# An eight-core transformer block: the score maxima with queries split 69 + 128, row-tiled products, and no padded copy of k

### Which function is being tuned?

```python
# tokens: x (128, 3, 224, 224) -> 196 patches of 768 values -> D = 256, one class token ahead: T = 197
h = tok(x) @ W.T + b;  h = concat(cls, h)
# attention on layernorm(h), H = 16 heads of 16 values, per head:
q_n = rms_norm(up(down(xh))) ; q = concat(q_n, q_n @ W_QR.T)       # 16 + 64 values
k_n = rms_norm(up(down(xh))) ; k = concat(k_n, xh @ W_KR.T)
scores = (q @ k.T) * HD ** -0.5
causal = triu(full((T, T), -inf), k=1)
attn = softmax(scores + causal)                                   # subtracts the maximum of each query
h = h + concat_heads((attn @ v) @ W_O.T)
# three cycles of a small gated feed-forward network on layernorm(h)
h = h + ffn(layernorm(h))
```

### What was edited?

The queries are split 69 + 128 in place of 128 + 69. The first 69 queries meet the first 70 keys; the last 128 queries meet all 198 keys. All these products contract over the 64 rows of one head, straight from `qT` and `kT`, so `kZ`, its memset and its DMA go away. The masks change shape with them. The four maxima over 128 x 512 and eight over 69 x 396 of an image become four over 69 x 280 and eight over 128 x 396. The order on TensorE and VectorE changes too: the last four head pairs' first part now comes behind both context products and waits for all six maxima of the first half, the fourth group of second halves waits for a maximum of the second half, and VectorE normalises the input of a later image (`hn_apply`) ahead of all maxima of the second half.

```diff
@@ -95,8 +95,8 @@
         w1_low = sb("w1_low", [P, FT, F1], F32R)
         ident_r = sb("ident_r", [P, P], F32R)
-        mask0 = sb("mask0", [P, 4, P], BF16)
-        mask1 = sb("mask1", [P, 2, E1], BF16)
+        mask0 = sb("mask0", [P, 4, E1], BF16)
+        mask1 = sb("mask1", [P, 2, P], BF16)
         rms_eps = sb("rms_eps", [P, 1])
         power = sb("power", [P, 2 * H])
@@ -208,9 +207,8 @@
         SETS = ((0, 1, 2), (3, 4, 5))
-        SBANK = (6, 7, 0, 1, 2, 3, 1, 0, 2, 3, 1, 5)
-
-        MAX_OF = (2, 4, 5, 6, 7)
+        FBANK = ((6, 1), (1, 3))
+        HBANK = ((7, 0), (2, 3), (0, 2), (1, 5))
         W = (6, 7)
         KB = (3, 4, 1, 5)
@@ -384,11 +381,11 @@
             sp.wait_ge(s_cp, N_CP)
             sp.wait_ge(s_kz, 1)
-            def pad(dst, src, pairs, s):
+            def pad_q():
                 for c in range(2):
                     rows = slice(c * P // 2, c * P // 2 + P // 2)
-                    sp.dma_start(dst[rows, c, pairs, :].bitcast(F32), src[rows, pairs, :].bitcast(F32)).then_inc(s, 16)
+                    sp.dma_start(qZ[rows, c, :, :].bitcast(F32), qT[rows, :, :].bitcast(F32)).then_inc(qZ_loaded, 16)
             def max_rows(m, half):
@@ -401,18 +398,13 @@
             def step(n, r):
-                par = 1 - r % 2
                 if there(n - 2):
                     max_rows(n - 2, 1)
                 if there(n - 1):
-                    for half in range(2):
-                        sp.wait_ge(kT_ready, n * 4 + 2 * half - 2)
-                        pad(kZ, kT[:, par, :, 0:P], slice(4 * half, 4 * half + 4), kZ_loaded[half])
                     if there(n - 2):
                         sp.wait_ge(t_done, n * 12 - 12)
-                    else:
-                        sp.wait_ge(qT_ready, n * 4)
-                    pad(qZ, qT, slice(0, H // 2), qZ_loaded)
+                    sp.wait_ge(qT_ready, n * 4)
+                    pad_q()
                 if n >= -3 and there(n + 3 + XB):
                     sp.wait_ge(tok_done, n * 2 + 8)
                     load_x(n + 3 + XB)
@@ -454,9 +446,9 @@
             g.affine_select(out=ident[:], in_=ident[:], compare_op=ALU.not_equal, fill=1.0, base=0,
                             pattern=[[-1, P]], channel_multiplier=1).then_inc(s_cp, 1)
             g.affine_select(out=mask0[:], in_=mask0[:], compare_op=ALU.is_ge, fill=NEG, base=0,
-                            pattern=[[0, 4], [-1, P]], channel_multiplier=1).then_inc(s_cp, 1)
-            g.affine_select(out=mask1[:], in_=mask1[:], compare_op=ALU.is_ge, fill=NEG, base=0,
-                            pattern=[[0, 2], [-1, E1]], channel_multiplier=1).then_inc(s_cp, 1)
+                            pattern=[[0, 4], [-1, E1]], channel_multiplier=1).then_inc(s_cp, 1)
+            g.affine_select(out=mask1[:], in_=mask1[:], compare_op=ALU.is_gt, fill=NEG, base=0,
+                            pattern=[[0, 2], [-1, P]], channel_multiplier=1).then_inc(s_cp, 1)
             g.affine_select(out=sign[:], in_=sign[:], compare_op=ALU.is_ge, fill=-1.0, base=P // 2 - 1,
                             pattern=[[0, 1]], channel_multiplier=-1).then_inc(s_cp, 1)
@@ -577,8 +569,7 @@
                 if there(n - 6) and n % 2 == 0 and n < B - 2:
                     norm2((n - 6) // 2)
-            g.memset(qZ[:].bitcast(F32), 0.0)
-            g.memset(kZ[:].bitcast(F32), 0.0).then_inc(s_kz, 1)
+            g.memset(qZ[:].bitcast(F32), 0.0).then_inc(s_kz, 1)
             pool.wait_ge(s_cv, N_CV)
             images(pool, step)
@@ -1015,18 +1006,20 @@
                     v.tensor_tensor(att[:M, t, :].rearrange("p (h d) -> p h d", d=HD), ctx_of(t)[:, :, 0:HD], r,
                                     ALU.mult).then_inc(att_ready, 1)
-            def max_first(m, i, k):
-
-                dve.wait_ge(s_done, m * 12 + k)
-                v.tensor_reduce(mx[:, 0, 4 * i:4 * i + 4], ps[:, SBANK[3 * i], :].rearrange("p (a b) -> p a b", b=P),
-                                AX.X, ALU.max, negate=True).then_inc(s_max, 1)
-
-            def max_halves(m, i, k):
+            def max_first(m, half, k):
                 for c in range(2):
                     dve.wait_ge(s_done, m * 12 + k + c)
-                    v.tensor_reduce(mx[:T1, 1, 4 * i + c:4 * i + 4:2],
-                                    ps[:T1, SBANK[3 * i + 1 + c], 0:2 * TE].rearrange("p (a b) -> p a b", b=TE),
+                    v.tensor_reduce(mx[:T1, 0, 8 * half + c:8 * half + 8:2],
+                                    ps[:T1, FBANK[half][c], 0:4 * E1].rearrange("p (a b) -> p a b", b=E1),
+                                    AX.X, ALU.max, negate=True).then_inc(s_max, 1)
+
+            def max_halves(m, i, k):
+
+                for c in range(2):
+                    dve.wait_ge(s_done, m * 12 + k + c)
+                    v.tensor_reduce(mx[:, 1, 4 * i + c:4 * i + 4:2],
+                                    ps[:, HBANK[i][c], 0:2 * TE].rearrange("p (a b) -> p a b", b=TE),
                                     AX.X, ALU.max, negate=True).then_inc(s_max, 1)
             def stats2(m):
@@ -1150,7 +1143,6 @@
                     embed_copy(n + 3, 1 - r % 2, 1)
                 if there(n - 1):
                     max_first(n - 1, 0, 1)
-                    max_first(n - 1, 1, 2)
                 if there(n):
                     k_sum(n, r, 0)
                 if there(n - 1):
@@ -1158,14 +1150,12 @@
                     max_halves(n - 1, 1, 5)
                 if there(n):
                     k_sum(n, r, 1)
-                if there(n - 1):
-                    max_first(n - 1, 2, 7)
                 if there(n + 2):
                     hn_apply(n + 2, 0)
                     hn_apply(n + 2, 1)
                 if there(n - 1):
-                    max_halves(n - 1, 2, 8)
-                    max_first(n - 1, 3, 10)
+                    max_first(n - 1, 1, 7)
+                    max_halves(n - 1, 2, 9)
                     max_halves(n - 1, 3, 11)
             images(dve, step)
@@ -1351,10 +1341,9 @@
             def mx_transpose(m, half):
-                for t in range(2):
-                    M = TS[t]
-                    mm = t_.transpose(ps[:H // 2, MB(m)[half], t * P:t * P + M],
-                                      mx[:M, t, half * H // 2:half * H // 2 + H // 2], ident[:M, :M])
+                for part, (at, M) in enumerate(((0, T1), (T1, P))):
+                    mm = t_.transpose(ps[:H // 2, MB(m)[half], at:at + M],
+                                      mx[:M, part, half * H // 2:half * H // 2 + H // 2], ident[:M, :M])
                 mm.then_inc(mx_transposed, 1)
             def hn_transpose(m, t):
@@ -1453,48 +1442,36 @@
                                       x[:M, c, k, f * P:f * P + P], ident[:M, :M])
                 mm.then_inc(x_done[c], 1)
-            def bank_free(m, use):
-
-
-                if use < 2 and there(m + 4):
-                    pe.wait_ge(hT_ready, m * 2 + 9 + use)
-                elif use == 1 and there(m + 3):
-                    pe.wait_ge(h_ready, m * 2 + 8)
-                elif 2 <= use < 6 and there(m - 1):
-                    pe.wait_ge(e_done, m * 12 + use - 7)
-                elif use == 11:
-                    if there(m + 2):
-                        pe.wait_ge(hnT_ready, m * 2 + 6)
-                elif use >= 6:
-                    pe.wait_ge(s_max, m * 12 + MAX_OF[use - 6])
-
-            def scores_first(m, i):
-
-                b = SBANK[3 * i]
-                bank_free(m, 3 * i)
-                for x_ in range(2):
-                    j = 2 * i + x_
-                    t_.matmul(ps[:, b, x_ * 2 * P:x_ * 2 * P + 2 * P].rearrange("p (a b) -> p a b", b=P),
-                              qT[:, j, 0:P], kZ[:, :, j, :], start=x_ == 0, stop=False)
-                t_.matmul(ps[:, b, :], ident_b[:], mask0[:].rearrange("p a b -> p (a b)"),
-                          start=False, stop=True).then_inc(s_done, 1)
-
-            def scores_mask(m, i):
-
-                for u in (1, 2):
-                    tail = ps[:T1, SBANK[3 * i + u], 0:2 * TE].rearrange("p (a b) -> p a b", b=TE)[:, :, P:TE]
-                    t_.matmul(tail, ident_b[:T1, :T1], mask1[:T1], start=False, stop=True).then_inc(s_done, 1)
+            def rows_of(c):
+
+                return slice(c * P // 2, c * P // 2 + P // 2)
+
+            def scores_first(m, par, half):
+
+
+                for j in range(4):
+                    for c in range(2):
+                        t_.matmul(ps[:T1, FBANK[half][c], j * E1:j * E1 + E1], qT[rows_of(c), 4 * half + j, 0:T1],
+                                  kT[rows_of(c), par, 4 * half + j, 0:E1], start=j == 0, stop=False)
             def scores_halves(m, par, i):
-                for u in (1, 2):
-                    bank_free(m, 3 * i + u)
-                for x_ in range(2):
-                    j = 2 * i + x_
+                for j in (2 * i, 2 * i + 1):
                     for c in range(2):
-                        rows = slice(c * P // 2, c * P // 2 + P // 2)
```

(71 more changed lines are left out.)

### What does the profiler show before the change?

One profiled execution on the slowest core, in us unless ns is written; L12 is line 12 of the kernel. 1 busy time (PEld: TensorE's weight loads), 2 busy tenths in 40 slices (PEclk: granted clock), 3 DMA queues, 4 the chain that ended last, 5 costly groups with the idle time before them and its releaser, 6 DMA issues.

```text
span 489.9 us, 11333 instructions; the slowest of 8 cores (485.4 to 489.9 us)
## 1 busy us (share of the span) xinstructions
PE 440.2 (90%) x4016; PEld 369.1 (75%) x4016; DVE 369.5 (75%) x923; ACT 325.1 (66%) x780; POOL 275.3 (56%) x426
## 2 busy tenths in 40 slices
PE   4988899999999999999999999998699889898750
PEld 4987789889898898898988877877588567575420
DVE  4766966979879779798797997687785587178784
ACT  1165778877877788788777887955645665556340
POOL 9456484775957858759668779563661000350042
PEclk9997999999999999999999897889889999999985
DMA  8434252453434524522323314333000000022003
GB/s 229 141 98 106 67 148 46 119 126 81 118 78 114 130 46 120 129 76 69 78 68 79 70 46 110 70 81 75 3 1 1 1 0 1 0 69 66 0 30 104
DMA packets 26721, 36.67 MB, mean 75 GB/s; under 512 B 2264, under 2 KB 22184, under 8 KB 26664
## 3 DMA queue, kind: packets, MB, share of 16 engines
q1 hardware_dynamic: 26664, 35.93, 29.2%
HBM read 11.13 MB, written 3.23 MB: 29 GB/s over the span
## 4 chain that ended last, share of the span: by engine, by line
PE 48%; DVE 22%; ACT 13%; POOL 7%; issue 6%; DMA 2%; SPq 0%; DVEq 0%; POOLq 0%; ACTq 0%
PE ps L1337 13%; PE ps L1747 8%; DVE mx L1028 6%; PE ps L1432 6%; PE ps L1393 5%; PE ps L1763 4%; ACT p L611 4%; DVE mx L1021 4%; DVE hn L956 4%; POOL qkv L511 2%; POOL p L495 2%; POOL qkv L509 2%; DMA w_tok<-in_w_tok 1%; ACT p L615 1%; ACT a L800 1%
## 5 line engine op out<-in xcount | busy, mean ns | idle before, releaser
L1337 PE MATMUL ps<-xb,w_tok 128*128 128x196 f32 x384 | 85.2, 356 | 2.2 <-DMA xb<-in_x 1.9
L596 POOL TENSOR_SCALAR h<-h,fin 128x256 f32<-128x256 f32 (+1 forms) x28 | 19.5, 710 | 90.4 <-DVE fin L1229 90.4
L1337 PEld LDWEIGHTS ps<-xb,w_tok 128*128 128x128 f32 x384 | 65.5, 200 | 2.8 <-issue 2.1
L1028 DVE TENSOR_REDUCE mx<-ps 69x2 f32<-69x396 f32 x128 | 64.7, 552 | 2.5 <-PE ps L1486 2.4
L611 ACT ACTIVATE p<-ps 128x394 f32<-128x394 f32 x128 | 57.5, 511 | 5.9 <-PE ps L1393 5.0
L495 POOL TENSOR_SCALAR_AFFINE_SELECT p<-p 128x512 f32<-128x512 f32 x64 | 43.7, 682 | 27.4 <-ACT p L611 27.4
L1021 DVE TENSOR_REDUCE mx<-ps 128x4 f32<-128x512 f32 x64 | 42.3, 680 | 22.2 <-PE ps L1479 22.2
L509 POOL TENSOR_TENSOR qkv<-qkv,early 128x256 f32<-128x256 f32 (+1 forms) x32 | 23.1, 722 | 59.1 <-DVE qkv L987 59.1
L1393 PE MATMUL ps<-qZ,kT 128*128 128x396 f32 (+1 forms) x256 | 50.9, 341 | 3.2 <-ACT mxT L604 1.2
L1393 PEld LDWEIGHTS ps<-qZ,kT 128*128 128x128 f32 (+1 forms) x256 | 41.8, 187 | 7.6 <-issue 2.4
L1763 PE MATMUL ps<-a,feed 128*128 128x394 f32 x96 | 37.5, 512 | 5.5 <-ACT a L800 5.5
(11 more groups left out here) (200 smaller groups left out, 1210.8 us busy)
## 6 DMA issues: line engine op xcount, KB each, us to landing
qZ<-qT SPq DMA_DIRECT2D x32, 396.0 KB, 5.1
xb<-in_x SPq DMA_DIRECT2D x16, 588.0 KB, 6.3
kZ<-kT SPq DMA_DIRECT2D x64, 128.0 KB, 2.6
out<-h SPq DMA_DIRECT2D x8, 256.0 KB
out<-h SPq DMA_DIRECT2D x8, 138.0 KB
qZ<-mxT SPq DMA_DIRECT2D x64, 3.1 KB
feed<-in_feed SPq DMA_DIRECT2D x1, 582.5 KB, 11.1
w_tok<-in_w_tok SPq DMA_DIRECT2D x1, 512.0 KB, 7.1
```

The source lines that it names most:

```text
L1028: v.tensor_reduce(mx[:T1, 1, 4 * i + c:4 * i + 4:2], ps[:T1, SBANK[3 * i + 1 + c], 0:2 * TE].rearrange("p (a b) -> p a b", b=TE), AX.X, AL ...
L1337: mm = t_.matmul(ps[:, W[ft], 0:NP], w_tok[:, k, ft * P:ft * P + P], xb[:, m % XB, k, :], start=k == 0, stop=k == KT - 1)
```

### How fast was the old version?

| | |
|---|---|
| median of the runs | 491.93 us |
| profiled execution, its time and the span of its slowest core | 491.64 us, 489.9 us |
| busy in the span | PE 440.2 us (90%), DVE 369.5 (75%), ACT 325.1 (66%), POOL 275.3 (56%) |
| PE busy from 60 to 140 us of the span | 79.33 of 80.00 us |
| granted PE clock, 140 to 220, 220 to 300, 300 to 340 us | 1.00, 0.94, 0.91 |
| DVE maxima of 128 queries x 512 (L1021) | 64 of 680 ns |
| DVE maxima of 69 queries x 396 (L1028) | 128 of 552 ns |
| PE products with kZ (L1477) | 128 of 345 ns |
| DMA kZ<-kT | 64 of 128 KB, 2.6 us to landing |

### What happened to the run time?

The edit cost 3.7% of the run time.

The changed kernel takes 510.69 us, the median of four runs, beside 491.75 us of the kernel before: a ratio of 1.0374 with a 95% interval of 1.033 to 1.0418, so 3.7% slower. The profiled execution took 511.49 us, its slowest core 509.8 us. TensorE's busy time hardly moved (439.3 us beside 440.2), VectorE's fell from 369.5 to 362.0.

A forecast was written before the change was run, and what follows sets the result against it. TensorE, busy 79.33 of 80 us, was taken to bound a 19.57 us step, with VectorE close behind in the max pass. Savings nearly all became waits at full clock; about 2 us stayed at lower clock: 489.5 us, range 482 to 496.

The forecast's parts named there:

- Its path: In the loop step, GpSimd holds VectorE's cast until 207.16, then normalising, then the first maximum TensorE's fourth group waits for.
- TensorE's products: Max pass on TensorE: smaller first parts, second parts 0.3 us longer; 0.7 to 0.8 us less work a step.
- VectorE's four first maxima: Max pass on VectorE: from 2 x 1.29 us to about 4 x 0.34, 1.2 us less.
- The late start: Start of the max pass: first product 0.3 us later for bank 1, first maximum near 203.85 instead of 203.08.
- The fourth group's wait: TensorE, ready at 209.3, idles 0.6 us until a maximum near 209.9, behind 1.59 us of normalising.
- The sum: Over the step, at full clock: nearly all the gain turns into waits, the last transposes again at 212.7.
- The rival named in the prediction: First products and fourth group start 0.4 us later a step than reckoned, over 15 steps: 497.5 us; slower given 0.32.
- The gain at a lower clock: Where the clock is 0.91 to 0.94, some 0.3 us stays in each of six or seven steps: about 2 us.

### Why was the prediction wrong?

The prediction was 489.5 us, a small gain, with 482 to 496 as its range; 510.69 us was measured. Its path was right, and on it two durations were wrong that had been carried over from the trace of before.

**The main cause of the outcome.** Normalising the later image's input was put on VectorE ahead of the second half's first maxima, where it meets GpSimd's subtractions for q and stands on TensorE's path. With that one order put back, and the new split and all else kept, the kernel took 1.006 (1.004 to 1.0081) of the time before, against 1.0374 with it: some 15 of the 19 us on the slowest core, and 1.00 of the 1.24 us that a step had grown. With that one order put into the old kernel, old split kept, 491.67 us became 499.27 us in one run, with a wait of 1.11 us on TensorE.

**TensorE's products: nearly right.** The prediction reckoned 0.7 to 0.8 us less a step. Start to start, the changed kernel's max pass takes 1.60, 1.05 and 0.56 us in its three places, 3.21 in all, where it took 4.11: 0.90 less. Two errors partly cancel: the products taken out had cost 2.37 us a step and not 2.1, as the third and fourth took 0.66 and 0.64 us and not half of 1.07, and the second parts with their masks grew by 0.44 us and not 0.3. VectorE's four first maxima were to fall by 1.2 us; from start to start they fell from 0.60 to 0.36 us each, so by about 1.0.

**The late start: right for the products, short for the first maximum.** The products now need at their start a bank that an exponential still reads; 0.3 us was forecast and 0.37 measured. The first maximum starts 1.33 us after the first product and not 0.71, as the masks now come behind both second parts. Together it starts 0.99 us later in the step, where 0.77 was forecast.

**The fourth group's wait: the step that failed.** It was reckoned as 0.6 us and measured as 1.41. The path is the one described, through GpSimd, the cast of k, the normalising and the first maximum. Two terms were mis-sized:

- The normalising was taken over at 1.59 us for the pair. In the place the change gave it, it takes 2.24: the 128-row instruction starts at 219.59 us while GpSimd is 0.29 us into the first of two subtractions for q (219.30, 1.70 us together), and ends at 221.14, behind both. Before, a maximum that reads PSUM ran while GpSimd did the first of them, and the normalising started at 208.62 us, 0.90 us into the 1.63 us of the pair. With GpSimd's subtractions for q (and one of two for k) cut to one head of 16, the same instruction takes 443 ns and not 1498.
- GpSimd was taken to release the cast at an unchanged time. Counted from the exponentials that start its chain, the cast starts 5.92 us behind them (212.81 to 218.73), where it was 5.45 (201.71 to 207.16). The first maxima end later, so VectorE's first cast of k starts 0.38 us into GpSimd's fourth select and no longer 0.11 us ahead of it, and the select takes 1.30 us in place of 0.84. With the masks of the first part alone moved ahead, directly behind its products, the select takes 0.83 us again and the time falls from 1.0374 to 1.023 (1.0198 to 1.0263).

The two are 0.65 and 0.47 us, 1.12 together. TensorE came to the group some 0.4 us later in the step than reckoned, by small waits named below, so its wait grew by 0.81 and not by all of it.

The Trainium skill, "SBUF — State Buffer", section "Who interferes with whom", says that VectorE and GpSimd share a pair of ports as an exclusive lock, that casts and scalar operations of VectorE can take it and that its reductions on this chip never do. The trace agrees on which operations meet GpSimd's: the cast and the normalising, while the maxima over 396 columns take 552 to 555 ns before and after. The page also gives the lock to whichever issues first, for the whole instruction. Two measurements do not follow that by their recorded starts: the select was recorded 0.38 us ahead of the cast, and it was the select that grew, while the cast took its 0.41 us; and the normalising ended behind two subtractions, not only behind the one that was under way. The sizes here are the measured ones; recorded starts on GpSimd are rough, so when it took the ports is not shown.

**What was left out.** The prediction began with TensorE, busy 79.33 of 80 us, as what bounds the step. It did, but not alone: between 201.71 and 212.77 us of a step the chain of waits ran through ScalarE, GpSimd and VectorE, and TensorE waited 0.23 us for its end. Products saved in that stretch could gain nothing as long as that chain kept its length, and a longer chain meant a longer step. The sum had every saving absorbed by waits up to where the old step ended, so it could not come out slower. In the trace the changed step is the old one less 0.90 of products and 0.23 of the old wait, plus 0.37 ahead of the first products, 1.41 ahead of the fourth group, 0.25 between the two context products (a maximum), 0.11 in the normalised input's transposes and 0.20 ahead of the embedding's transposes (ScalarE's copies): 1.21 us, where the step grew by 1.24 (19.57 to 20.81). The rival named in the prediction, starts slipping by a further 0.4 us a step for 497.5 us, had the right form and a third of the size.

**The gain at a lower clock: not seen.** About 2 us were to stay where the clock is below 1.00. On the profiled core the clock of the changed kernel was 1.00 from 220 to 300 us, with TensorE busy 71.20 us of 80 and no longer 77.95, and 0.76 from 300 to 340 where it was 0.91. In the same execution four cores at 1.00 from 60 to 340 us span 502.1 to 504.5 us, 16.8 us more in the mean than four such cores before (485.6 to 487.7), and the two with 0.76 span 509.5 and 509.8. So the waits cost 16 to 17 us at full clock, and of what the slowest core lost beyond that, the clock there is the likely part; why it fell is not shown.

**Is the split worth anything by itself?** With normalising behind the first maxima and the first part's masks directly behind its products, the time is 1.0061 (1.0039 to 1.0082) of before, slower by a little. Its step is 19.68 us, 0.11 more than before, so the 0.78 us saved on TensorE there are spent in waits, mainly 0.38 us for an exponential's bank, about 0.5 for the transposed maxima on ScalarE and 0.23 for ScalarE's copies. Thirteen steps of 0.11 us are 1.4 of the 3 us. In the profiled executions the median of the eight cores grew by 1.2 us (488.4 beside 487.2), about what the steps give; the slowest, 493.7 us, read a clock of 0.80 from 300 to 340 us, the other seven 0.88 to 0.96. No run took one of these three waits away.

### What carries over to other kernels?

A duration read from a trace belongs to its place: before an operation on VectorE or GpSimd is moved, look at what the other of the two runs beside it in the new place, above all for casts and scalar operations from SBUF to SBUF. The maxima here, reductions that read PSUM, kept their 552 to 555 ns beside GpSimd's work and are the ones to put there; which of the two properties spares them was not separated. What TensorE waits for comes ahead of what only a later step needs. Work saved on an engine that was 99% busy was worth nothing here beyond the next wait on the loop's other chains, so follow those (here GpSimd's and ScalarE's) before counting it.

### What did the runs show of the hardware?

- A VectorE instruction that meets GpSimd can lose more than one GpSimd instruction's time: the 128 x 256 normalising takes 399 ns at its shortest in the changed kernel, 717 ns on average with its order put back behind the maxima, and 1498 ns where two GpSimd instructions (1.70 us together) follow one another beside it.
- It goes both ways: a GpSimd select of 0.64 us took 1.30 us when a 0.41 us cast fell into it, though it had begun first by the recorded starts, and 0.83 us when the cast had begun 0.23 us earlier.
- Products over 64 rows with 69 weights and 70 columns follow each other at 30 ns (eight in 0.24 us, 213.84 to 214.08), and those with 128 weights and 198 columns at 93 ns (eight in 0.74).
